# Splitting the score maxima into bf16 parts before, rather than after, their transpose

## The diff under test

The three bf16 parts are made on VectorE from `maxes` in the row layout (128 rows by 48 columns) by a copy, a subtraction, a copy and a subtraction, at the end of the core's reductions. TensorE turns the 36 columns of a tile (3 parts of 12 heads) with a bf16 matmul against minus identity, which also negates. ScalarE makes one copy of 36 rows instead of two of 12, and one DMA instead of three brings the rows to `stack_q`.

```diff
             def load_max(B, s):
-                sp.wait_ge(msplit_done[s], u + 1)
-                for part in range(PARTS):
-                    sp.dma_start(stack_q[s][KS + part:KS + part + 1, :, :], mparts[s][:, part, :]
-                                 ).then_inc(mrows_in[s], 16)
+                k, n = B.job(f"mt{s + 1}")
+                sp.wait_ge(read[k], n)
+                sp.dma_start(stack_q[s][KS:KM, :, :], mparts[s][:, :]).then_inc(mrows_in[s], 16)
...
                 act.wait_ge(full[k], n)
-                nc.scalar.mul(mparts[s][:, 0, :], work[k][0:HEADS, 0:W], -1.0)
-                nc.scalar.mul(mneg[s][:], work[k][0:HEADS, 0:W], -1.0).then_inc(read[k], 1)
+                nc.scalar.copy(mparts[s][:, :], work[k][0:PARTS * HEADS, 0:W]).then_inc(read[k], 1)
...
-            def max_rest(B, s, u):
-                k, n = B.job(f"mt{s + 1}")
-                dve.wait_ge(read[k], n)
-                nc.vector.tensor_tensor(mrest[s][:], mneg[s][:], mparts[s][:, 0, :],
-                                        ALU.subtract).then_inc(mrest_done[s], 1)
-
-            def max_split(B, s, u):
-                dve.wait_ge(mrest_done[s], u + 1)
-                nc.vector.tensor_copy(mparts[s][:, 1, :], mrest[s][:]).then_inc(mmid_done[s], 1)
-                dve.wait_ge(mmid_done[s], u + 1)
-                nc.vector.tensor_tensor(mparts[s][:, 2, :], mrest[s][:], mparts[s][:, 1, :],
-                                        ALU.subtract).then_inc(msplit_done[s], 1)
+            def split_maxima(passes):
+
+                dve.wait_ge(mx_read, STEPS * (passes + 1))
+                nc.vector.tensor_copy(max_parts[:, :, 0, :], maxes[:]).then_inc(mhigh_done, 1)
+                dve.wait_ge(mhigh_done, passes + 1)
+                nc.vector.tensor_tensor(max_rest[:], maxes[:], max_parts[:, :, 0, :],
+                                        ALU.subtract).then_inc(mrest_done, 1)
+                dve.wait_ge(mrest_done, passes + 1)
+                nc.vector.tensor_copy(max_parts[:, :, 1, :], max_rest[:]).then_inc(mmid_done, 1)
+                dve.wait_ge(mmid_done, passes + 1)
+                nc.vector.tensor_tensor(max_parts[:, :, 2, :], max_rest[:], max_parts[:, :, 1, :],
+                                        ALU.subtract).then_inc(msplit_done, 1)
...
+                if B.c2:
+                    split_maxima(B.passes)
                 if B.c1:
                     if above(i):
                         dve.wait_ge(h1_kept, i)
...
-                if B.c2:
-                    max_rest(B, 1, i - 1)
-                    max_split(B, 1, i - 1)
                 if B.c1:
                     dve.wait_ge(rstd_done[0], i + 1)
                     row_norm(h1_next, xn1, xn_done[0], tiles())
...
+                if B.a:
+                    split_maxima(B.passes + int(B.c2))
                 if B.c2:
                     normalise(B, 1, i - 1, 1)
                     normalise(B, 1, i - 1, 2)
-                if B.a:
-                    max_rest(B, 0, i + 1)
-                    max_split(B, 0, i + 1)
...
             def max_columns(B, s, passes):
                 k, ps = begin(B, f"mt{s + 1}")
-                pe.wait_ge(mx_read, STEPS * (passes + 1))
+                pe.wait_ge(msplit_done, passes + 1)
                 for n, b, T, R in tiles():
-                    last = nc.tensor.transpose(ps[0:HEADS, b * S + COLS[T].start:b * S + COLS[T].stop],
-                                               maxes[0:R, n, :], ident[0:R, 0:R])
+                    last = nc.tensor.matmul(ps[0:PARTS * HEADS, b * S + COLS[T].start:b * S + COLS[T].stop],
+                                            max_parts[0:R, n, :, :].rearrange("p a h -> p (a h)"), minus_ident[0:R, 0:R],
+                                            start=True, stop=True)
                 last.then_inc(full[k], 1)
```

More of the change, by code:

```diff
@@ L219, in vit_tower @@
         maxes = sb("maxes", [P, NT, HEADS])
-        mparts = [sb(f"mparts{s}", [HEADS, PARTS, W], BF16) for s in (1, 2)]
-        mneg = [sb(f"mneg{s}", [HEADS, W]) for s in (1, 2)]
-        mrest = [sb(f"mrest{s}", [HEADS, W]) for s in (1, 2)]
+        max_parts = sb("max_parts", [P, NT, PARTS, HEADS], BF16)
+        max_rest = sb("max_rest", [P, NT, HEADS])
+        minus_ident = sb("minus_ident", [P, P], BF16)
+        mparts = [sb(f"mparts{s}", [PARTS * HEADS, W], BF16) for s in (1, 2)]
         val = [sb(f"val{s}", [P, NT, HEADS, 2 * DH]) for s in (1, 2)]
@@ L275, in vit_tower @@
         split_done = sem2("split_done")
-        mrest_done, mmid_done, msplit_done = sem2("mrest_done"), sem2("mmid_done"), sem2("msplit_done")
+        mhigh_done, mrest_done, mmid_done, msplit_done = (sem(f"m{x}_done") for x in ("high", "rest", "mid", "split"))
         bst1_done, mvimg_done = sem("bst1_done"), sem("mvimg_done")
@@ L320, in load_stack, with load_max @@
                                      parts[s][p0:p1, g, part, :]).then_inc(stack_in[piece][s], 16)
-            def load_max(s, u):
-                sp.wait_ge(msplit_done[s], u + 1)
-                for part in range(PARTS):
-                    sp.dma_start(stack_q[s][KS + part:KS + part + 1, :, :], mparts[s][:, part, :]
-                                 ).then_inc(mrows_in[s], 16)
+            def load_max(B, s):
+                k, n = B.job(f"mt{s + 1}")
+                sp.wait_ge(read[k], n)
+                sp.dma_start(stack_q[s][KS:KM, :, :], mparts[s][:, :]).then_inc(mrows_in[s], 16)
             def store(u):
@@ L345, in body @@
                 if B.c2:
-                    load_max(1, i - 1)
+                    load_max(B, 1)
                 if B.c3:
@@ L352, in body @@
                 if B.a:
-                    load_max(0, i + 1)
+                    load_max(B, 0)
             pipeline(nc.sync, units, body)
@@ L516, in high_parts, with max_rows @@
                                          bias=group_b[s][:, g:g + 1]).then_inc(high_done[s], 1)
-            def high_max(B, s, u):
+            def max_rows(B, s, u):
                 if above(u):
-                    act.wait_ge(mrows_in[s], 16 * PARTS * u)
+                    act.wait_ge(mrows_in[s], 16 * u)
                 k, n = B.job(f"mt{s + 1}")
                 act.wait_ge(full[k], n)
-                nc.scalar.mul(mparts[s][:, 0, :], work[k][0:HEADS, 0:W], -1.0)
-                nc.scalar.mul(mneg[s][:], work[k][0:HEADS, 0:W], -1.0).then_inc(read[k], 1)
+                nc.scalar.copy(mparts[s][:, :], work[k][0:PARTS * HEADS, 0:W]).then_inc(read[k], 1)
             def values(B, s):
@@ L562, in body @@
                 if B.c2:
-                    high_max(B, 1, i - 1)
+                    max_rows(B, 1, i - 1)
                 if B.c1:
@@ L571, in body @@
                 if B.a:
-                    high_max(B, 0, i + 1)
+                    max_rows(B, 0, i + 1)
                     values(B, 0)
@@ L600, in _ @@
                 nc.vector.memset(t[DB:P, :, :], 0.0)
-            for t in (mv_img, mv, tok_next, att, h2, down, yn):
+            for t in (mv_img, mv, tok_next, att, h2, down, yn, maxes):
                 nc.vector.memset(t[:], 0.0)
@@ L611, in _ @@
             dve.wait_ge(const_in, 16)
+            nc.vector.tensor_scalar(minus_ident[:], ident, -1.0, None, ALU.mult)
             dve.wait_ge(fold_full, 2)
@@ L901, in core @@
                             if step == 0:
-                                pe.wait_ge(mrows_in[s], 16 * PARTS * (u + 1))
+                                pe.wait_ge(mrows_in[s], 16 * (u + 1))
                             if above(STEPS * number + step - 1):
```

## The computation

```python
att = jax.nn.softmax(jnp.einsum('bshd,bthd->bhst', q, k) / jnp.sqrt(jnp.float32(D_HEAD)), axis=-1)
msa = jnp.einsum('bhst,bthd->bshd', att, v).reshape(n, SEQ, HIDDEN_D)
```

## The kernel as it stood

| | |
|---|---|
| time, median of 3 runs | 4732.45 us (4731.08 to 4734.24) |
| profiled execution, its own time | 4730.39 us |
| its span | 4728.6 us |
| granted TensorE clock, mean | 0.965 |
| busy: TensorE, VectorE, ScalarE, GpSimd | 90%, 72%, 49%, 44% |
| chain of waits, by engine | PE 68%, DVE 16%, issue 7%, ACT 5%, POOL 3%, DMA 0% |

### Profiler output for the unedited kernel

How to read it: one execution, slowest core, us unless ns; L and a number is a source line. 1 busy time by engine, 2 the same in 40 slices (tenths; PEclk the granted TensorE clock), 3 DMA queues, 4 the chain that set the end, 5 groups by cost and what they waited for, 6 DMA issues and landing times.

```text
span 4728.6 us, 118311 instructions
## 1 busy us (share of the span) xinstructions
PE 4253.4 (90%) x37256; PEld 2933.7 (62%) x37256; DVE 3405.9 (72%) x9433; ACT 2305.6 (49%) x5441; POOL 2097.8 (44%) x2375
## 2 busy tenths in 40 slices
PE   6899999999999999999999999999999999999986
PEld 4566666666666666666666666666666666666653
DVE  4777777777777777777777777777777777777763
ACT  1444544544554555455445445445445545554452
POOL 3444444444444444444444444444444444444432
PEclk8999999999999999999999999999999999999997
DMA  3344444444444445435444444444444444454431
GB/s 94 76 72 73 73 73 74 70 73 77 70 69 78 73 66 80 74 62 80 72 68 76 71 73 72 73 74 70 72 78 70 68 79 73 64 81 75 62 50 24
DMA packets 389118, 337.45 MB, mean 71 GB/s; under 512 B 56016, under 2 KB 380752, under 8 KB 380752
## 3 DMA queue, kind: packets, MB, share of 16 engines
q1 hardware_dynamic: 389072, 336.85, 43.4%
HBM read 81.23 MB, written 19.37 MB: 21 GB/s over the span
## 4 chain that ended last, share of the span: by engine, by line
PE 68%; DVE 16%; issue 7%; ACT 5%; POOL 3%; DVEq 0%; SPq 0%; ACTq 0%; DMA 0%; POOLq 0%
PE sc_bank L906 11%; PE mx_bank L884 11%; PE work L970 10%; PE av_bank L927 9%; PE work L981 8%; DVE xn L691 6%; PE work L938 5%; PE work L927 4%; PE work L957 4%; DVE maxes L624 3%; PE work L992 2%; PE work L1113 2%; POOL tok L424 2%; DVE bst L680 2%; DVE h_next L769 2%
## 5 line engine op out<-in xcount | busy, mean ns | idle before, releaser
L624 DVE TENSOR_REDUCE maxes<-mx_bank 128x2 f32<-128x394 f32 (+1 forms) x3072 | 1649.4, 560 | 743.5 <-PE mx_bank L884 723.6
L499 ACT ACTIVATE probs<-sc_bank 128x394 f32<-128x394 f32 (+1 forms) x3072 | 1435.4, 498 | 482.7 <-PE sc_bank L906 475.0
L884 PE MATMUL mx_bank<-stack_k,stack_q 96*128 96x197 bf16 (+1 forms) x6144 | 1019.5, 253 | 176.2 <-DVE maxes L624 165.7
L906 PE MATMUL sc_bank<-stack_q,stack_k 99*128 99x197 bf16 (+1 forms) x6144 | 1035.4, 251 | 67.2 <-ACT probs L499 58.6
L375 POOL TENSOR_TENSOR parts<-rest,ones 128x394 bf16<-128x394 f32 x384 | 331.4, 863 | 1317.6 <-DVE rest L667 1317.6
L884 PEld LDWEIGHTS mx_bank<-stack_k,stack_q 96*128 96x128 bf16 (+1 forms) x6144 | 545.6, 107 | 562.3 <-DVE maxes L624 270.3
L906 PEld LDWEIGHTS sc_bank<-stack_q,stack_k 99*128 99x128 bf16 (+1 forms) x6144 | 532.2, 106 | 317.7 <-ACT probs L499 252.6
L1012 PE MATMUL work<-const,xin 128*128 128x192 f32 (+1 forms) x3072 | 546.0, 328 | 0.9 <-DVE down_b L614 0.8
L927 PE MATMUL av_bank<-probs,val 128*32 128x197 f32 x8192 | 528.3, 341 | 0.0
L1012 PEld LDWEIGHTS work<-const,xin 128*128 128x128 f32 (+1 forms) x3072 | 457.5, 166 | 28.6 <-DVE down_b L614 1.3
L389 POOL TENSOR_TENSOR var_eps<-mv,eps 128x4 f32<-128x4 f32 x192 | 53.5, 279 | 890.6 <-DVE mv L685 890.6
(11 more groups left out here) (118 smaller groups left out, 6630.2 us busy)
## 6 DMA issues: line engine op xcount, KB each, us to landing
xin<-x_dram SPq DMA_DIRECT2D x64, 1182.0 KB, 5.2
stack_q<-parts SPq DMA_DIRECT2D x768, 98.5 KB, 3.6
stack_k<-parts SPq DMA_DIRECT2D x768, 98.5 KB, 4.9
stack_q<-parts SPq DMA_DIRECT2D x768, 49.2 KB, 4.4
stack_k<-parts SPq DMA_DIRECT2D x768, 49.2 KB, 2.4
out_dram<-res SPq DMA_DIRECT2D x64, 192.0 KB
out_dram<-res SPq DMA_DIRECT2D x64, 103.5 KB
stack_q<-mparts SPq DMA_DIRECT2D x384, 9.2 KB
```

Of the source, the lines that this page charges most:

```text
L499: nc.scalar.activation(probs[0:ROWS[T], q % 2, T, 2 * hp:2 * hp + 2, :], sc_bank[step % 2][0:ROWS[T], 0:2 * S].rearrange("p (h s) -> p h s ...
L624: nc.vector.tensor_reduce(maxes[0:ROWS[T], 2 * b + T, h:h + 2], mx_bank[step % 2][0:ROWS[T], 0:2 * S].rearrange("p (h s) -> p h s", h=2), ...
L884: last = nc.tensor.matmul(mx_bank[step % 2][0:ROWS[T], h * S:(h + 1) * S], part(stack_q[s], KS, h0 + h, b, COLS[T]), part(stack_k[s], KS, ...
L906: last = nc.tensor.matmul(sc_bank[step % 2][0:ROWS[T], h * S:(h + 1) * S], part(stack_k[s], KM, h0 + h, b, COLS[T]), part(stack_q[s], KM, ...
```

## Measured

Slower: a run takes 4.5% more time than it did.

The change made the kernel slower: 4942.99 us (4940.72 to 4944.46, four runs) against 4731.76 us (4729.53 to 4734.24, four runs), a ratio of 1.0446 with a 95% interval of 1.0433 to 1.0459. That is 211 us, or 3.3 us for each of the 64 loop passes.

A forecast was written before the change was run, and what follows sets the result against it. TensorE, busy for 90% of the span, was taken to set the pace. +0.75 us for the delay less 0.2 us from GpSimd gave +0.55 us a pass, times 64, +35 us: 4767 us, between 4738 and 4795.

The forecast's parts named there:

- the right side: Whole kernel: slower, chance 0.80, against within 0.2% 0.13 and faster 0.07.
- the right place: End of the first core: last attention transposes start near 2029.3 rather than 2028.57, moving the reciprocal into h1 about 0.75 us.
- The split's duration: On VectorE behind yn at the first core's end: four dependent steps of 0.15 to 0.2 us, 0.7 in all.
- TensorE's stand for the split: At the first core's end: TensorE stands until about 2029.0, as the new matmuls need the split behind yn.
- The new bf16 matmuls: Transposes of the maxima at the first core's end: about half of the old 0.51 us.
- Nothing there absorbs it: Behind the first core's end: the embedding on TensorE moves too, so the delay of about 0.75 us stays whole.
- The removed split was hidden: Old split, ended at 2034.35: mostly hidden, as xn then stood 0.32 us more for the GpSimd power.
- The GpSimd gain: GpSimd steps ahead of xn: without the old split beside them they may shrink by 0.2 us.
- At the second core's end: The split fits ahead of its matmuls; TensorE stands for ScalarE's copy of attT, so cheaper transposes buy nothing.
- The fewer copies and DMAs: One copy fewer at the second core's end buys nothing; DMA has 0% of the chain, so fewer give nothing.

## Afterwards

### Why the prediction was wrong

The prediction had the right side and the right place, but 35 us where 211 were measured. The main cause is one size: how long the split of the maxima takes on VectorE at the end of the first core, where GpSimd's operations hold it. With GpSimd made to start its two pairs of operations only after the split, and nothing else altered, the kernel took 4744.02 us instead of 4942.99. Up to 35 us of that return (an estimate, 0.55 us a pass) come from the row normalisation yn ahead of the split, which GpSimd had slowed before the change too.

The profile before had the warning. The row normalisation yn ended at 2028.26, and GpSimd's operations behind it, yg (yn times a row of weights) and res (its sum with the residual), ran on until 2031.43, just where the split was to go:

```profile
2027.21 0.94 POOL L409 TENSOR_TENSOR yg<-yn,const 128x384 f32<-128x384 f32 x1 [0.85 <-DVE yn L691]
2028.34 0.87 POOL L409 TENSOR_TENSOR yg<-yn,const 128x384 f32<-128x384 f32 x1 [0.19 <-DVE yn L691]
2029.16 2.27 POOL L416 TENSOR_TENSOR res<-yg,h2b 128x384 f32<-128x384 f32 x2
```

- **The split's duration: the step that failed.** The prediction estimated 0.7 us for the four steps, from small operations that took 0.28 us a pair. Beside GpSimd's yg and res they took 0.17, 0.87, 0.89 and 0.94 us, with the gaps 2.99 us from the start of the first to the end of the last. By themselves, in the kernel where GpSimd waits, they took 0.18 to 0.21 us each, so the estimate was good for an undisturbed VectorE. yn itself took 1.79 us beside yg, and 1.24 us once yg was held back. The prediction reckoned with GpSimd as a gainer from the removed split, but not as the one that would hold the new split. The Trainium skill, on the page "SBUF — State Buffer", section "Who interferes with whom", says that VectorE's second pair of SBUF ports is GpSimd's only pair; a VectorE operation with two SBUF inputs contends for it with a GpSimd operation that reads SBUF, as does a copy or cast in a two-port mode with any, and whichever comes second waits for the whole of the other. By that rule a subtraction of the split that starts behind a running GpSimd operation waits until it ends; the trace agrees, with ends of 2116.11 and 2118.02 us behind GpSimd's 2116.05 and 2117.95. The second copy was held as long, 0.89 us; which mode the copies ran in, no run here shows.
- **TensorE's stand for the split.** It was forecast at 1.2 us, until 2029.0 from 2027.8, and was 3.33 us. In program order nothing of the transposes, the embedding and h1 (the first residual sum) could pass it; that part of the reasoning held. The new bf16 matmuls that transpose the parts, forecast at half of the old 0.51 us, took 0.52 us at the low clock, and 0.36 us where it stayed at 1.00.
- **The clock: not foreseen.** Behind a stand of 3.33 us the granted clock was 0.50 and the embedding's 36 matmuls took 8.17 us instead of 6.01; behind a stand of 0.69 us it stayed at 1.00. With TensorE kept busy by 14 further matmuls through the same delay the time was 4878.75 us, so the clock adds 64 us to the 146 us of the delay with all else that the change alters. Half of the embedding's lengthening was hidden, because before the change TensorE had stood for VectorE behind the embedding anyway, at the matmuls for the maxima; with the 14 matmuls most of that wait is back, 135.7 us of the 165.7 before the change.
- **"Nothing there absorbs it": partly wrong.** The waits of the matmuls for the maxima shrank from 165.7 to 53.9 us, so about half as much as the new wait of 215.4 us came out of an old one. By the run with 14 further matmuls some 30 us of these 112 go with the delay (165.7 to 135.7), and the other 82 with the slower embedding. Two clock falls also changed places: the matmuls behind xn that read xT2, which ran at a granted clock of 0.57 before, fell from 410.5 to 330.2 us busy, and those of the feed-forward's first layer rose from 115.5 to 182.2 us. In the kernel where GpSimd waits, with a stand of only 0.69 us, they are 334.8 and 187.3 us, so this exchange isn't the price of the long stand; which other part of the change brings it is open.
- **What held.** The removed split was hidden: the wait of the row normalisation xn for the GpSimd power grew from 0.32 to 1.41 us. The GpSimd gain was there too: the power took 1.02 us instead of 1.12 and the addition before it 0.20 instead of 0.44, so that xn started 1.41 us behind the last of its statistics instead of 1.75, a gain of some 0.3 us where 0.2 were forecast. At the second core's end the new transposes were ready in time, and the last attention transposes waited for ScalarE's copy as before, 0.40 us instead of 0.24. The fewer copies and DMAs moved nothing that the chain shows.

### What to carry to other kernels

Before moving small VectorE operations, look at what GpSimd does in the stretch where they are to go: four steps of 0.2 us became 3 us there, and one wait on GpSimd's side gave nearly all of it back. When TensorE has to wait for such a chain, price the stand and what runs behind it: here the first matmuls behind 3.33 us of standing ran at half the clock. Then ask which waits further on the delay replaces, since only the rest reaches the end.

### What was not expected of the hardware

- A VectorE operation of 48 columns took 0.87 to 0.94 us beside GpSimd's 0.86 to 0.97 us operations, and 0.18 to 0.21 us without them. Three steps in a row were each held once; between the steps GpSimd's next operation went first (2115.19 and 2116.01, against 2115.24 and 2116.15 for the steps).
- Of the two stands of TensorE ahead of the new transposes, 0.69 us left TensorE's clock at 1.00 and 3.33 us was followed by 0.50. A stretch of 4 us with TensorE busy for 2.20 us was followed by 0.57 in the kernel before, and one with 2.35 us busy by 1.00 in the kernel where GpSimd waits: where the clock falls in a pass differs between kernels that are alike there.
- Moving the split ahead of yn, which all but frees TensorE of the wait (5.5 us in the whole execution), was slower (4805.79 us) than leaving it behind yn and holding GpSimd back (4744.02 us); 12 us of the difference of 57 us in the spans are idle time of TensorE, and 45 us are longer execution of as many instructions, at a mean granted clock of 0.955 against 0.960. Why the clock is lower there is open.
